# Before attention: roots of variances moved to GpSimd, odd tiles of values to ScalarE, the last keys behind the first shift rows

**Trace summary.** One profiled execution on the slowest core, in us unless ns is written; L12 is line 12 of the kernel. 1 busy time (PEld: TensorE's weight loads), 2 busy tenths in 40 slices (PEclk: granted clock), 3 DMA queues, 4 the chain that ended last, 5 costly groups with the idle time before them and its releaser, 6 DMA issues.

```text
span 2195.9 us, 64719 instructions; the slowest of 8 cores (2188.4 to 2195.9 us)
## 1 busy us (share of the span) xinstructions
PE 2007.7 (91%) x23738; PEld 813.0 (37%) x23738; DVE 879.0 (40%) x1860; ACT 2072.3 (94%) x2364; POOL 417.8 (19%) x479
## 2 busy tenths in 40 slices
PE   4789999999999999999978799989899898998977
PEld 2543334443334433344433333423234232342324
DVE  5843444334443344443322224333443323433345
ACT  5779999999999999999999999999999999999964
POOL 4434543114541134431100000000000000000000
PEclk9999999999999999999999999999999999999998
DMA  9641212112112012222481221112411114121021
GB/s 246 191 95 28 55 37 42 33 50 45 43 39 50 24 47 64 47 55 58 87 149 45 47 91 42 45 25 54 121 45 44 34 33 127 40 45 45 4 94 39
DMA packets 59696, 137.46 MB, mean 63 GB/s; under 512 B 13108, under 2 KB 34072, under 8 KB 53448
## 3 DMA queue, kind: packets, MB, share of 16 engines
q1 hardware_dynamic: 32424, 88.29, 16.2%
q0 software_dynamic: 26976, 45.05, 8.6%
HBM read 112.34 MB, written 33.46 MB: 66 GB/s over the span
## 4 chain that ended last, share of the span: by engine, by line
ACT 54%; PE 29%; issue 11%; DVE 3%; DMA 1%; ACTq 1%; POOL 1%; DVEq 0%; POOLq 0%
ACT pt L1443 51%; PE psS L775 9%; PE psX L795 5%; PE psZ L812 4%; PE psP L694 3%; PE psP L825 2%; DMA wv_s<-wv 1%; PE psP L850 1%; PE psP L862 1%; PE psP L686 1%; ACT zb L1422 1%; PE pn L862 1%; PE pr L686 0%; PE psP L838 0%; ACT L1443 0%
## 5 line engine op out<-in xcount | busy, mean ns | idle before, releaser
L1443 ACT ACTIVATE pt<-psS 128x1024 bf16<-128x1024 f32 x2048 | 1919.3, 1033 | 24.7 <-PE psS L775 19.6
L775 PE MATMUL psS<-Qb,Kb 64*64 64x512 bf16 x8192 | 838.7, 396 | 121.8 <-ACT pt L1443 103.3
L795 PE MATMUL psX<-pt,Vb 64*64 64x512 bf16 x4096 | 598.2, 379 | 0.5 <-ACT pt L1443 0.2
L795 PE MATMUL psY<-pt,Vb 64*64 64x512 bf16 x4096 | 592.4, 379 | 0.0
L775 PEld LDWEIGHTS psS<-Qb,Kb 64*64 64x64 bf16 x8192 | 267.0, 103 | 824.8 <-issue 805.4
L812 PE MATMUL psZ<-pt,ones_s 128*32 128x512 bf16 x4096 | 318.1, 388 | 0.5 <-ACT pt L1443 0.5
L795 PEld LDWEIGHTS psX<-pt,Vb 64*64 64x64 bf16 x4096 | 244.9, 106 | 95.9 <-issue 11.4
L795 PEld LDWEIGHTS psY<-pt,Vb 64*64 64x64 bf16 x4096 | 223.6, 106 | 0.0
L1574 POOL DMA_DIRECT2D attn_s<-anbuf x31 | 17.3, 557 | 733.3 <-DVE anbuf L1143 727.9
L1524 POOL TENSOR_TENSOR Est<-tec,tos 128x512 bf16<-128x512 f32 x47 | 61.7, 1314 | 331.8 <-DVE toc L995 331.8
L1088 DVE STREAM_TRANSPOSE zt<-psZ 128x512 f32<-128x512 f32 x64 | 45.9, 717 | 188.5 <-PE psZ L812 187.7
(11 more groups left out here) (227 smaller groups left out, 1695.4 us busy)
## 6 DMA issues: line engine op xcount, KB each, us to landing
Kb<-K_s SPq DMA_DIRECT2D x188, 128.0 KB, 4.2
Vb<-V_s SPq DMA_DIRECT2D x23, 1024.0 KB, 5.5
xb<-x SPq DMA_DIRECT2D x32, 512.0 KB, 6.0
V_s<-vst POOLq DMA_DIRECT2D x64, 128.0 KB, 2.3
x<-x SPq DMA_DIRECT2D x16, 512.0 KB, 7.6
out<-zb POOLq DMA_DIRECT2D x12, 512.0 KB, 9.5
K_s<-Est POOLq DMA_DIRECT2D x32, 128.0 KB, 2.2
K_s<-Ost POOLq DMA_DIRECT2D x32, 128.0 KB, 2.4
```

The lines of the kernel that those rows point to most:

```text
L775: mm = te.matmul(psS[kh * 64:kh * 64 + 64, p * 1024 + hd * 512:p * 1024 + hd * 512 + 512], Kb[ks % 3][r:r + 64, k0:k0 + 64], Qb[u % 3][m][ ...
L795: mm = te.matmul(bank[hd * 64:hd * 64 + 64, :], Vb[vs % 2][r:r + 64, j * 128 + hd * 64:j * 128 + hd * 64 + 64], pt[r:r + 64, p0 + hd * 512 ...
L1443: sc.activation(pt[:, r * 1024:r * 1024 + 1024], psS[:, p * 1024:p * 1024 + 1024], AF.Exp, scale=SCALE).then_inc(s_se, 1)
```

**Starting point.**

| what | us |
|---|---|
| measured, median of 3 (lowest, highest) | 2265.04 (2196.82, 2435.67) |
| the profiled execution's own time | 2197.44 |
| its span (slowest core; all 8: 2188.4 to 2195.9) | 2195.9 |
| busy over the span: TensorE, ScalarE, VectorE, GpSimd | 2007.7, 2072.3, 879.0, 417.8 |
| ScalarE, 2048 exponentials of scores | 1919.3 |
| first tile normalized; weights of values landed; first scores | 13.94; 45.1; 140.65 |
| VectorE, statistics and shift of one tile (ns) | 686 + 675 + 209 + 154 + 208 |
| VectorE, one of the four products of a rotation (ns) | 691 |
| ScalarE, eviction of a transposed tile, square of a projection (ns) | 998, 597 |

**Task.**

```python
def layernorm(x):                       # over the 1024 features
    return (x - mean(x)) / sqrt(var(x) + 1e-5)

def attention(x):                       # x: (4, 4096, 1024), 16 heads
    q = rope((x @ Wq).reshape(b, s, 32, 32)) * 32 ** -0.5
    k = rope((x @ Wk).reshape(b, s, 32, 32))
    v = (x @ Wv).reshape(b, s, 16, 64)
    probs = softmax(q @ k.T)            # 32 maps, two for each head
    w = probs[0] - lam * probs[1]       # the two maps of a head
    a = w @ v
    a = a * rsqrt(mean(a * a) + 1e-5) * g * (1 - LAMBDA_INIT)
    return a.reshape(b, s, 1024) @ Wo

x = x + attention(layernorm(x))
x = x + experts(layernorm(x))           # a gate over 8, two experts with silu
```

**Change tried.** The root of each tile's variance is taken by GpSimd, as one power with exponent -0.5, instead of the two activations on ScalarE; GpSimd's stores are put in the order of VectorE's loop, with a power for tile t + 3 ahead of each step. The odd ones of the 16 tiles of values are evicted by ScalarE, with a semaphore of its own, and no longer by VectorE; what counted VectorE's evictions by a label's place now counts by its place among those that VectorE takes. After the largest norms VectorE writes the first shift rows ahead of the rotated sums of the last keys, where it wrote the sums first; the last tile of values, an odd one, is ScalarE's and stands ahead of the root of the largest norms there.

```diff
+def on_scalar(label):
+    return label[:2] == ("v", 0) and label[2] % 2 == 1
...
+TAKEN = {x: n for n, x in enumerate(x for x in ORDERED if not on_scalar(x))}
...
 
         def open_use(label):
-            if taken_before(label) > 0:
-                te.wait_ge(s_pe, taken_before(label))
+            before = bank_before(label)
+            if before is not None and on_scalar(before):
+                te.wait_ge(s_pv, before[2] // 2 + 1)
+            elif before is not None:
+                te.wait_ge(s_pe, TAKEN[before] + 1)
...
-                if c == 7 and part == 3:
+                if part == 2:
+                    keep_values(("v", 0, 2 * c))
+                elif c == 7:
+                    first_shifts()
                     last_keys()
-                    first_shifts()
-                keep_values(("v", 0, 2 * c + part - 2))
...
-        def rstd(t):
-            a = t % XB
-            sc.wait_ge(s_var, t + 1)
-            sc.activation(rsp[:, 24 + a:25 + a], rsp[:, a:a + 1], AF.Ln).then_inc(s_lnl, 1)
-            sc.wait_ge(s_lnl, t + 1)
-            sc.activation(rsp[:, 8 + a:9 + a], rsp[:, 24 + a:25 + a], AF.Exp, scale=-0.5
-                          ).then_inc(s_rstd, 1)
...
-        def squares(t):
+        def keep_odd(vt):
+            sc.wait_ge(s_pu, USE[("v", 0, vt)] + 1)
+            if vt >= 3:
+                sc.wait_ge(s_vst[0][1], 16 * (vt // 2))
+            sc.copy(vst[1][:, :], bank_of(("v", 0, vt))[:, :]).then_inc(s_pv, 1)
+
+        def take_projections(t):
             c, part = (t - 1) // 4 - 1, (t - 1) % 4
             if c >= 0 and part == 0:
...
                 square(("k", 0, c, 1))
             if 0 <= c < FIRST_Q and part >= 2:
                 square(("q", 0, c, part - 2))
-
-        rstd(0)
-        rstd(1)
+            if c >= 0 and part == 3:
+                keep_odd(2 * c + 1)
+
         for t in range(NT):
             normalize(t)
             if t >= 1:
                 keep_turned(t - 1)
-            if t + 2 < NT:
-                rstd(t + 2)
             if t == 5:
                 lambda_exps()
-            squares(t)
+            take_projections(t)
         keep_turned(NT - 1)
-        squares(NT + 1)
-        squares(NT + 2)
+        for t in range(NT, NT + 5):
+            take_projections(t)
 
...
         shift_root(0)
-        sc.wait_ge(s_pe, FIRST_MAIN)
+        sc.wait_ge(s_pe, TAKEN[("k", 0, 7, 1)] + 1)
...
+        gp.memset(half[:, 0:1], -0.5)
+        gp.memset(half[:, 1:2], 0.5).then_inc(s_half, 1)
+        gp.wait_ge(s_half, 1)
         for b in range(3):
             load_weight("kqv"[b], 0)
             gp.memset(Kb[b][:, :], 1.0)
...
         def store_values(q, vt):
             b = vt % 2
-            gp.wait_ge(s_pe, USE[("v", q, vt)] + 1)
+            if on_scalar(("v", q, vt)):
+                gp.wait_ge(s_pv, vt // 2 + 1)
+            else:
+                gp.wait_ge(s_pe, TAKEN[("v", q, vt)] + 1)
             gp.dma_start(out=V_s.rearrange("r p f -> p r f")[:, 2 * q:2 * q + 2, vt * 256:vt * 256 + 256],
                          in_=vst[b].rearrange("p (r f) -> p r f", r=2)[:, :, :]
                          ).then_inc(s_vst[q][b], 16)
...
-        for c in range(NCH):
-            if c == 7:
-                load_weight("k", 1)
-            rotate("k", 0, c)
-            if c < FIRST_Q:
+        def rstd(t):
+            a = t % XB
+            gp.wait_ge(s_var, t + 1)
+            gp.tensor_tensor(rsp[:, 8 + a:9 + a], rsp[:, a:a + 1], half[:, 0:1], op=ALU.pow
+                             ).then_inc(s_rstd, 1)
+
+        for t in range(3):
+            rstd(t)
+        for t in range(NT + 5):
+            if t + 3 < NT:
+                rstd(t + 3)
+            c, part = (t - 1) // 4 - 1, (t - 1) % 4
+            if c < 0:
+                continue
+            if part == 0:
+                if c == 7:
+                    load_weight("k", 1)
+                else:
+                    rotate("k", 0, c)
+            elif part == 1 and c < FIRST_Q:
                 rotate("q", 0, c)
-            store_values(0, 2 * c)
-            store_values(0, 2 * c + 1)
+            elif part >= 2:
+                store_values(0, 2 * c + part - 2)
+        rotate("k", 0, 7)
         store_row(0)
         load_weight("v", 1)
```

More of the change, by code:

```diff
@@ L257 @@
 USE, ROT, SQUARE, FIRST_MAIN, FIRST_END = use_numbers()
+def on_scalar(label):
+    return label[:2] == ("v", 0) and label[2] % 2 == 1
 ROT_MAIN = NCH + FIRST_Q
+ORDERED = sorted(USE, key=USE.get)
+TAKEN = {x: n for n, x in enumerate(x for x in ORDERED if not on_scalar(x))}
 VALUES, SUMS = value_order()
@@ L335, in build_program @@
     s_var = sem("s_var")
-    s_lnl = sem("s_lnl")
     s_rstd = sem("s_rstd")
@@ L343, in build_program @@
     s_pe = sem("s_pe")
+    s_pv = sem("s_pv")
+    s_half = sem("s_half")
     s_re = sem("s_re")
@@ L411, in build_program @@
     rsp = sb(st, "rsp", [128, 32], F32)
+    half = sb(st, "half", [128, 2], F32)
     Kb = [sb(st, f"Kb{i}", [128, S], BF16) for i in range(3)]
@@ L511, in bank_of, with bank_before @@
         return END_BANKS[LAST.index(label) % 6]
-    def taken_before(label):
+    def bank_before(label):
         k = USE[label]
         if k < FIRST_MAIN:
-            return max(k - 5, 0)
+            return ORDERED[k - 6] if k >= 6 else None
         if k < FIRST_END:
-            return k
+            return ORDERED[k - 1]
         n = LAST.index(label)
-        return USE[LAST_OUT[2 + n] if n < 6 else LAST[n - 6]] + 1
+        return LAST_OUT[2 + n] if n < 6 else LAST[n - 6]
     hT_v = hT.rearrange("p (c t) -> p c t", c=NCH)
@@ L754, in tensor_program @@
                 first_norms(2)
-        te.wait_ge(s_pe, 1 + max(USE[x] for x in USE if USE[x] < FIRST_MAIN and USE[x] % 6 >= 4))
+        shared = [x for x in ORDERED[:FIRST_MAIN] if USE[x] % 6 >= 4]
+        te.wait_ge(s_pe, 1 + max(TAKEN[x] for x in shared if x in TAKEN))
+        te.wait_ge(s_pv, 1 + max(x[2] // 2 for x in shared if x not in TAKEN))
         te.wait_ge(s_sqp, len(SQUARE))
@@ L785, in value_tile @@
                 if n == 0:
-                    te.wait_ge(s_pe, FIRST_MAIN)
+                    te.wait_ge(s_pe, FIRST_MAIN - 8)
+                    te.wait_ge(s_pv, 8)
                 if n >= 1:
@@ L845, in gate @@
             if lo == 0 and c < 3:
-                te.wait_ge(s_pe, USE[("t", c, t, 1)] + 1)
+                te.wait_ge(s_pe, TAKEN[("t", c, t, 1)] + 1)
             if lo == 0 and c == 3:
@@ L906, in turn_last @@
                 if t == 0:
-                    te.wait_ge(s_pe, USE[("wo", 3, 0, a)] + 1)
+                    te.wait_ge(s_pe, TAKEN[("wo", 3, 0, a)] + 1)
                 else:
@@ L919, in tensor_program @@
             last_proj(t, h, 0, NCH - 1)
-        te.wait_ge(s_pe, FIRST_END)
+        te.wait_ge(s_pe, FIRST_END - 8)
         last_proj(1, 1, 0, NCH - 1)
@@ L1010, in largest @@
             ve.reduce_max(red[lo:hi, :], bank_of(label)[lo:hi, :], axis=AX.X).then_inc(s_pe, 1)
-            ve.wait_ge(s_pe, USE[label] + 1)
+            ve.wait_ge(s_pe, TAKEN[label] + 1)
             for j in range(lo // 32, hi // 32):
@@ L1033, in last_keys @@
             ve.wait_ge(s_kst[0][b], stored("k", 0, b) - 32)
-            ve.wait_ge(s_pe, USE[("k", 0, 7, 1)] + 1)
+            ve.wait_ge(s_pe, TAKEN[("k", 0, 7, 1)] + 1)
             ve.tensor_tensor(Est[b][:, :], tec[:, :], tos[:, :], op=ALU.subtract).then_inc(s_re, 1)
@@ L1191, in stats2 @@
         def stats2(c, t):
-            ve.wait_ge(s_pe, USE[("wo", c, t, 1)] + 1)
+            ve.wait_ge(s_pe, TAKEN[("wo", c, t, 1)] + 1)
             ve.bn_stats(bst[:, 0:6], x1[t][:, 0:512])
@@ L1209, in first_choice @@
             lg3 = lg.rearrange("p (t e) -> p t e", e=8)
-            ve.wait_ge(s_pe, USE[("g", c, 3)] + 1)
+            ve.wait_ge(s_pe, TAKEN[("g", c, 3)] + 1)
             step(ve.reduce_max(gs[:, 0:4], lg3, axis=AX.X))
@@ L1292, in stats_last @@
         def stats_last(t):
-            ve.wait_ge(s_pe, USE[("wo", 3, t, 1)] + 1)
+            ve.wait_ge(s_pe, TAKEN[("wo", 3, t, 1)] + 1)
             ve.bn_stats(bst[:, 0:6], x1[t][:, 0:512])
@@ L1360, in square @@
             else:
-                sc.wait_ge(s_pe, USE[label] + 1)
+                sc.wait_ge(s_pe, TAKEN[label] + 1)
             if kind == "k":
@@ L1420, in silu @@
         def silu(c, e, t):
-            sc.wait_ge(s_pe, USE[("e", c, e, t, 1)] + 1)
+            sc.wait_ge(s_pe, TAKEN[("e", c, e, t, 1)] + 1)
             sc.activation(zb[t][:, :], zb[t][:, :], AF.Silu).then_inc(s_sil, 1)
@@ L1480, in silu_half @@
         def silu_half(t, h):
-            sc.wait_ge(s_pe, USE[("e", 3, 1, t, h)] + 1)
+            sc.wait_ge(s_pe, TAKEN[("e", 3, 1, t, h)] + 1)
             sc.activation(zb[t][:, h * 512:h * 512 + 512], zb[t][:, h * 512:h * 512 + 512], AF.Silu
@@ L1518, in rotate @@
             if (kind, q, c) != ("k", 0, 7):
-                gp.wait_ge(s_pe, USE[(kind, q, c, 1)] + 1)
+                gp.wait_ge(s_pe, TAKEN[(kind, q, c, 1)] + 1)
```

(4 more changed lines are left out.)

**After the run.** The edit hardly moved the run time (-0.3%).

| what | before | after |
|---|---|---|
| median of 9 runs (us) | 2198.39 | 2191.98 |
| ratio after to before, with its 95% interval | | 0.997 [0.9957, 0.9982] |
| span of the profiled execution, slowest core (us) | 2195.9 | 2188.9 |
| first exponential of the scores, mean of the 8 cores | 139.8 | 139.8 |
| from there to the end of the last one, mean of the 8 cores | 1979.4 | 1974.8 |

The 2265.04 us that stand above for the kernel before are the median of three executions, two of which were disturbed; 2198.39 is that of all nine, and the ratios, and the means over several executions further down, leave such executions out. The kernel became about 6.5 us faster (2198 x 0.003). The two last rows, worked out from the starts and ends of the exponentials in the two traces, hold the surprise: attention begins when it did, and is shorter.

A forecast was written before the change was run, and what follows sets the result against it. ScalarE's exponentials were taken to bound attention, VectorE the stage before it. 2196 us less 5 from the chunks plus 0.5 for later shift rows made about 2191 us, range 2178 to 2270; within 2% 0.88, faster 0.07, slower 0.05.

The forecast's parts named there:

- the change leaves the exponentials alone: Attention, from about 140 us on: ScalarE's 2048 exponentials, 1919.3 us in all, stay untouched; only their start can shift.
- five microseconds from the chunks: Stage before attention: VectorE sets each four-tile chunk's pace; 0.5 to 0.7 us saved for each of eight, about 5 us.
- may come no later: Start of the stage: first power some 4 us late, but transfers stay busy, so value weights may still land at 45 us.
- a power on GpSimd hides: Stage before attention: GpSimd works only 8.27 of 20 us, so powers up to some 2 us each should hide.
- The strongest way to a slower kernel: GpSimd, in order, holds powers behind rotations and stores: 1.5 us for each of 32 tiles, about 2240 us; slower 0.05.
- the last eviction ahead of the root: End of the stage: ScalarE evicts the last values before the maxima's root; shift rows come about half a microsecond later.

**Why the prediction landed near the time, by a sum that was wrong.**

The forecast was 2191 us, 4.5 less than the profiled 2196, and the time after is 2191.98, at a ratio of 0.997. The size came out by luck: the forecast put the whole gain into the stage before attention, and that stage did not become shorter.

**The step that failed: the change leaves the exponentials alone, "so it can at most shift their start".** The first exponential starts at 139.8 us in the mean of the cores before and after, and the time from the first to the end of the last fell from 1979.4 to 1974.8 us. The main cause of the measured gain is where ScalarE's instruction stream is cut. Every 128 instructions its issuing stands still for some 0.28 us (two neighbouring waits start 0.334 us apart there, 0.055 elsewhere). In the kernel before 40 of 41 such cuts in attention fell behind a wait, most of them just ahead of the exponential that ScalarE was due to start; in the changed kernel 35 of 42 fall behind an activation and ahead of a wait, and at 34 of these 35 the interval between two exponentials is as long as without a cut, to 0.003 us. The change did that by chance, since it takes 105 instructions, an odd number, out of ScalarE's stream ahead of attention. One more wait of ScalarE, on a semaphore that has its value already, put ahead of the exponentials of the kernel before, and nothing else, made it 0.9974 of its time [0.9961, 0.9987] with 1975.6 us from first to last exponential; two waits more gave 0.999 [0.9975, 1.0006] and 1980.4 us; one wait more in the changed kernel took its gain away, 0.999 [0.9975, 1.0005] and 1981.1 us. Forecasting this needs a count of instructions and not only of microseconds; the rows that the forecast rested on, of busy time, could not show it. What stays open is the exact share: by the traces the one wait alone gave 3.8 us in attention and the change 4.6, but the one wait in the changed kernel cost 6.3, and the ranges of the cores overlap. The delays at the cuts are also more than the gain, 8.6 us at the 41 places of the kernel before, because the changed kernel loses 1.5 us at its own open cuts and 2.4 in other intervals, where what it waits for was not taken apart.

The Trainium skill's page Runtime: NRT & Kernel Launch, section Instruction fetch mechanics, has each engine refill its instruction memory in blocks of 16 KiB, 256 instructions, at a cost that is "mostly hidden". This case's traces differ in the size for ScalarE, a cut every 128 instructions, which is what counts here, and they show when it is not hidden: when the cut stands between a wait and the instruction that the whole kernel is waiting for.

**The step that was half right: five microseconds from the chunks.** The forecast took eight evictions off VectorE and two activations for each tile off ScalarE, and counted 0.5 to 0.7 us for each of eight chunks. Over the six chunks that can be measured from start to start, four traces with the work of before took 77.0 to 77.8 us and four with the changed work 74.5 to 75.3, so 2.4 us less in the mean, 0.4 for each. The mechanism held, and VectorE's busy time fell from 17.80 to 17.14 us in the 20 us from 80 us on; the term of about 5 us was about twice too large, for over the whole stage the changed work is worth 2.5 us by the traces, as the next step shows.

**The step that was wrong: the value weights "may come no later".** They did come later, and by the traces that took the chunks' gain back. The forecast looked at the wrong thing: the first normalization is indeed late (the first shift at 18.58 us waits 4.55 us for its power, ScalarE's first table load of 1.28 us comes behind that, and the first tile is normalized from 20.2 us instead of 13.9), and it cost nothing that can be seen. What costs are two clearings of 128x1 and the wait for them, which stand ahead of the first weight load and let GpSimd issue it at 1.86 us instead of 1.60. With them moved behind the loads, the changed kernel's first exponential came at 138.1 and 138.3 us instead of 139.8 and 141.3; with them put into the kernel before, it came at 143.1 instead of 139.8 to 141.6. So a quarter of a microsecond at the start was 2.4 us at the end of the stage in the means of the traces, in either kernel, and the changed work by itself is worth 2.5 (138.2 against 140.7 with the early issue, 140.55 against 143.1 with the late one). These are means of one to three traces each, and traces of kernels with the same stage lie up to 1.8 us apart. By the mean span of the cores, over the timed executions, the clearings ahead of the loads cost the kernel before 1.6 us, and moving them gave the changed kernel 0.5: the direction is shown, the size only roughly. By the packets in the traces (mean of the cores), the software queue with the weights had moved 0.19 to 0.22 MB in the first 10 us where the load was issued at 1.60 us, and 0.07 to 0.08 MB where it was issued at 1.86; GpSimd's issue takes 1.05 us, and the loads of the second to fourth token tile are issued from 1.96 us on in either case. That these pass ahead fits the numbers, but it was not tried apart, nor why the weights never catch up.

**Right: a power on GpSimd hides.** It takes 0.56 us where up to 2 us were allowed for. VectorE waited for powers 5.8 us in all, 4.55 of them for the first one. The strongest way to a slower kernel, powers held behind GpSimd's rotations and stores, did not come.

**Right: the last eviction ahead of the root.** ScalarE evicts the last values until 138.19 us and only then takes the root, so the shift rows are written from 139.06 instead of 138.94. From the start of the last chunk's keys to the first exponential it takes 12.4 to 12.6 us in the traces of the changed work, 12.1 to 12.2 in those of before: 0.4 us, half a microsecond was forecast. What putting the sums behind the rows is worth by itself was not tried.

The sum as the traces show it: 2.5 us less from the changed work, 2.4 more from the late weight load, 4 to 6 less from the cuts, which makes 4 to 6 us less; the interval of the ratio holds 4 to 9. By the mean span of the cores, over the timed executions, the changed kernel is 7.1 us shorter than the kernel before (2187.1 against 2194.2, not run side by side): one wait more is worth 4.4 us in the kernel before and costs 6.4 in the changed one, so the cuts make 4.4 to 6.4 of it, and 0.7 to 2.7 are left for everything else.

**What to carry to other kernels.**

Lay the instructions of the engine that sets the pace beside each other, one by one, before a small gain is put down to the work that was changed: here 0.3% came from the number of instructions ahead of the loop, and one satisfied wait in the right place gives most of it alone. Where a stage at the start waits for transfers, look at the order and the moment of the first issues: here two small clearings ahead of one of them, 0.26 us, took back much of what the work saved in the stage had won. So a small saving on the busiest engine of a stage is to be counted only together with what has moved at the stage's start.

**What the runs showed of the hardware.**

ScalarE's stream is cut at every 128th instruction, waits counted, at the same place of the count in all kernels of this study, and a cut holds its issuing for about 0.28 us (0.334 us between two neighbouring waits there, 0.055 elsewhere). At 34 of the 35 cuts of the changed kernel that fall between an activation and a wait this costs nothing. A power of 128x1 on GpSimd takes 0.56 us. A weight load issued 0.26 us later, with token loads close behind it, let the products that need the third weight load start 1.5 to 2.4 us later, in the mean of the cores and traces.
